# Cross-attention with a routed expert layer: straight code for the steps and the slots, and the row scaling on ScalarE instead of GpSimd

## The chip, the cores and the metric

One core of one Trainium2 chip runs the whole kernel. The metric is the device time of one execution in microseconds (us), taken as the median of several runs. Engines are called PE (TensorE), PEld (its weight loads), DVE (VectorE), ACT (ScalarE), POOL (GpSimd) and SP (SyncE) in the profile.

## The reference

The input x is 4 x 1024 tokens of width 256. It goes through cross-attention against 4 x 77 context rows, and then through a layer with a shared expert and the best two of eight routed experts:

```python
x = x + attention(layernorm(x), ctx, ctx, mask, Wq, bq, Wk, bk, Wv, bv, Wo, bo)   # 16 heads of 16
x = x + ffn(layernorm(x), ...)

# ffn: xt is 4096 x 256, E = 8 experts, K = 2 of them for each token
scores = softmax(xt @ gate_w.T)
top_vals, idx = top_k(scores, K)
weights = take_along_axis(scores, idx, axis=1)
xs = xt[:, None, :] * weights[:, :, None]          # rows scaled by their routing weight
for e in range(E):
    h = silu(xs @ w1[e].T + b1[e])
    x2 = h @ w2[e].T + b2[e]
    x3 = xs @ w3[e].T + b3[e]
    y = y + sum(x2 * x3 * (idx == e), axis=1)
z = silu(xt @ sw1.T) * (xt @ sw2.T) @ sw3.T
return y + z
```

## The kernel before

Tokens are worked on in 8 groups (g) of 512, each of 4 tiles (t) of 128 rows. The five engines have programs of their own, written by hand, and meet through semaphores; `Event.wait(engine, g)` is such a wait. Each engine's instructions run in the order in which they are written.

**Attention steps.** A step s does the attention of group s and, beside it, the output projection, the second layernorm and the routing of group s - 1, and the front (layernorm, query projection) of group s + 1. Steps -1, 0 and 1 and the last one or two are written out. The steps between are the body of a hardware loop on every engine (`Fori(2, NG - 1)`, five turns; SyncE one fewer). In a step PE makes scores for each tile, transposes probabilities (L1417), multiplies them with values (L1428), and behind them comes the query projection for the next step. VectorE's order at the end of a step: the third tile's normalising, the routing weights (wtop, L1069), the positions of the rows among their experts (`route_pos`: posA L1077, posM L1081, base, posf), the low half of qT (L1154), which the next step's scores need, and the last tile's normalising. ScalarE does the exponentials (L717), the evictions of transposed probabilities (L725), both layernorms' scaling (L732) and other evictions.

**Row scaling and scatter.** GpSimd's order in a step: the small layernorm operations of group s - 1 and s + 1 (`scale_shift`, L597 to L602), the scatter of group s - 2 (8 indirect DMAs of 128 rows, L639), the addition of the output bias to the residual rows (xr, L656), and the scaling of group s - 1 (`scale_rows`): the token numbers ids go into column D of `scaled`, two multiplications of 128 x 1024 elements (L621) write xn2 times wtop into it, and ids is raised by 512. There is one buffer `scaled`, so a scaling waits (`scat`) for the scatter before it to land. Behind the last step GpSimd scatters group 6, scales group 7 and scatters it, and then scatters tails that fill up each expert's last tile.

**Shared expert, first half.** Behind the last step PE does the shared expert of groups 0 to 3, in four parts i each (`shared_up`, `shared_down`), with group 7's projection, layernorm and gate logits among them. ScalarE's `silu(g, i)` and VectorE's `gated`, `gated_low` feed it. Eight experts' weights are loaded, split into a high part on ScalarE (`raw_high`, L769) and a low part on VectorE (`raw_low`, L1098) in the same stretch. The part that ends with group 7's routing is called "the last groups" in this document, and the stretch of groups 1 to 3 behind it "the block".

**Expert slots.** The scattered rows make 72 tiles (NT) of one expert each. A slot t takes a tile through: SyncE loads its rows xs (`load_xs`, its own loop), PE transposes them (two slots ahead), multiplies with w1 and w3 (the slot's first products, L1351 on xsT), transposes the silu of a slot before and multiplies with w2; VectorE and ScalarE evict and split; GpSimd copies the rows' numbers (yidx, L689) and scatters the result (L698). PE and VectorE read the slot's expert number from SBUF into a register (`expert_reader`). `expert_slots` writes 4 slots out, loops 8 times over 8 slots, and writes the last 6 out; at each turn three numbers are read anew. The other four groups of the shared expert and the sums end the kernel.

Of the kernel before, what the change touches and what calls it, by code (L numbers as in the profile page):

```python
# [8 lines left out]
I32 = mybir.dt.int32  # L9
U32 = mybir.dt.uint32  # L10
ALU = mybir.AluOpType
ACT = mybir.ActivationFunctionType
AX = mybir.AxisListType.X

P = 128
B, S, D = 4, 1024, 256
# [5 lines left out]
GT = 512  # L22
NG = TOK // GT
GB_B = S // GT
TT = GT // P
# [13 lines left out]
NT = (2 * TOK) // P + E  # L39
# [7 lines left out]
NX = 4  # L47
# [42 lines left out]
def xattn_ffn_kernel(nc, x, ctxT, mask, mask_rows, wq, wk, wv, wo, bq, bk, bv, bo, gate, w13, w2, b13, b2,  # L90
# [7 lines left out]
    with ExitStack() as ctx:  # L98
# [86 lines left out]
        xn2 = sb1("xn2", [P, TT, D])  # L185
# [10 lines left out]
        wtop = sb1("wtop", [P, TT, 2])  # L196
# [7 lines left out]
        ids = sb1("ids", [P, 2 * TT])  # L204
# [133 lines left out]
        def apart(eng):  # L338


            eng.nop(nofuse=True)
# [16 lines left out]
        def expert_slots(eng, slot):  # L358

            for t in range(NX):
                slot(t, t, 0, t, t == NX - 1)
            with eng.Fori(0, (NT - 2 * NX) // (2 * NX)) as r:
                for n in range(2 * NX):
                    slot(r * (2 * NX) + NX + n, n % NX, r * 2 + 1 + n // NX, n, n == 2 * NX - 1)
            for t in range(NT - NX, NT + 2):
                slot(t, t % NX, t // NX, t - (NT - NX), t >= NT - 1)

        def has(t, shift):  # L370

# [38 lines left out]
        def _(sp):  # L410
# [29 lines left out]


            steps(step)
            with sp.Fori(2, NG - 2) as s:
                step(s, True, True, True)
            step(NG - 2, True, True, True)
            step(NG - 1, True, True, False)
# [130 lines left out]
        def _(pool):  # L577
# [32 lines left out]
                            rowhead.unsqueeze(2).broadcast_to([P, HH, SK]), ALU.mult)  # L610
                last.then_inc(s_kbd, 1)

            def scale_rows(g):


                w_ok.wait(pool, g)
                scat.wait(pool, g - 1)
                apart(pool)
                nc.gpsimd.tensor_copy(scaled[:, :, D:D + 1].bitcast(I32), ids[:, :].unsqueeze(2)).then_inc(ids_ok.sem, 1)
                for k in range(2):  # L620
                    last = nc.gpsimd.tensor_tensor(scaled[:, k * TT:(k + 1) * TT, 0:D], xn2[:, :, :],  # L621
                                                   wtop[:, :, k:k + 1].broadcast_to([P, TT, D]), ALU.mult)
                last.then_inc(scaled_ok.sem, 1)
                ids_ok.wait(pool, g)
                apart(pool)
                nc.gpsimd.tensor_scalar(ids[:, :], ids[:, :], float(GT), None, ALU.add).then_inc(idsn_ok.sem, 1)
                idsn_ok.wait(pool, g)

            def scatter(g):

                pos_ok.wait(pool, g)
                scat.wait(pool, g - 1)
                apart(pool)
                nc.gpsimd.tensor_copy(posi[:, :], posf[:, :]).then_inc(posi_ok.sem, 1)
                scaled_ok.wait(pool, g)
                posi_ok.wait(pool, g)
                apart(pool)
                for i in range(2 * TT):
                    pool.indirect_dma_start(  # L639
                        xs_d, bass.IndirectOffsetOnAxis(posi[:, i:i + 1], 0), scaled[:, i, :], None,  # L640
                    ).then_inc(scat.sem, 16)

            def step(s, ffn, att, front):
                if ffn:
                    g = s - 1
                    scale_shift(g, mv2, ve2, ng2, rs2, nm2, ln2_mv, ln2_ve, ln2_rs, ln2_nm, xn2_ok)
                if front:
                    scale_shift(s + 1, mv1, ve1, ng1, rs1, nm1, ln1_mv, ln1_ve, ln1_rs, ln1_nm, xn_ok)
                if ffn and not (isinstance(g, int) and g == 0):
                    scatter(g - 1)  # L650
                if att:

                    xr_in.wait(pool, s)
                    if isinstance(s, int) and s == 0:
                        pool.wait_ge(s_bias, 16 * 4)
                    nc.gpsimd.tensor_tensor(xr[:, :, :], xr[:, :, :],  # L656
                                            bo_sb[:, :].unsqueeze(1).broadcast_to([P, TT, D]),
                                            ALU.add).then_inc(xr_ok.sem, 1)
                if isinstance(s, int) and s == 0:
                    for b in range(1, B):  # L660
                        kbd_blocks(b)
                if ffn:
                    scale_rows(g)

            steps(step)
            with pool.Fori(2, NG - 1) as s:
                step(s, True, True, True)
            step(NG - 1, True, True, False)
            scale_shift(NG - 1, mv2, ve2, ng2, rs2, nm2, ln2_mv, ln2_ve, ln2_rs, ln2_nm, xn2_ok)
            scatter(NG - 2)  # L670
            scale_rows(NG - 1)
            scatter(NG - 1)


# [32 lines left out]
        def _(act):  # L707
# [21 lines left out]
            def normalise(g, src, rs, nm, nm_ok, dst, done):  # L729
# [3 lines left out]
                                                scale=rs[:, t:t + 1])  # L733
                last.then_inc(done.sem, 1)

            def high(g, dst, banks, done, hi):
                for c in range(DC):
                    done.wait(act, g, c)
                    nc.scalar.activation(dst[:, HI, c, :], banks[c][:, :], ACT.Copy).then_inc(hi.sem, 1)
# [7 lines left out]
            def etop_exp(g):  # L747
                d_ok.wait(act, g)
                nc.scalar.activation(etop[:, :, :], dtop[:, :, :], ACT.Exp).then_inc(e_ok.sem, 1)
# [7 lines left out]
            def raw_high(k):  # L757
                if k == NW + E // 2:
                    scaled_ok.wait(act, NG - 1)
                    x1_out.wait(act, NG - 1)  # L760
                    x2t_out.wait(act, NG - 1)
                if k == NW + E - 1:
                    rows_ready(act)
                raw_in[k % 2].wait(act, k // 2)
                if k < NW:
                    to, w = sw_sb[:, HI, k, :], w_raw[:, k % 2, 0:DC * I2]
                else:
                    to, w = we_sb[:, k - NW, HI, :], w_raw[:, k % 2, :]
                nc.scalar.activation(to, w, ACT.Copy).then_inc(raw_hi.sem, 1)  # L769

            def step(s, ffn, att, front):
                if ffn:
                    high(s - 1, attnT, GB, aT_done, aT_hi)
                if att:
                    exp_tile(s, 0)
                    probT_tile(s, 0)
                    exp_tile(s, 1)
                    probT_tile(s, 1)
                if ffn:
                    x2T_done.wait(act, s - 2)  # L780
                    scaled_ok.wait(act, s - 2)
                    normalise(s - 1, x1, rs2, nm2, ln2_nm, xn2, xn2_ok)
                if att:
                    exp_tile(s, 2)
                if ffn:
                    x2t_out.wait(act, s - 2)
                    gate_done.wait(act, s - 2)
                    high(s - 1, x2T, GB, x2T_done, x2T_hi)
                if front:
                    xnT_done.wait(act, s)  # L790
                    normalise(s + 1, xa, rs1, nm1, ln1_nm, xn, xn_ok)
                if isinstance(s, int) and s == -1:
                    weights_high()
                if att:
                    probT_tile(s, 2, (0, 1))
                if ffn:
                    gate_out(s - 1)
                if att:
                    probT_tile(s, 2, (2,))
                if front:  # L800
                    q_done.wait(act, s)
                    high(s + 1, xnT, GB, xnT_done, xnT_hi)
                if att:
                    exp_tile(s, 3)
                if ffn:
                    etop_exp(s - 1)
                if att:
                    probT_tile(s, 3)
                if front:
                    s_done.wait(act, s)  # L810
                    if isinstance(s, int) and s == -1:
                        act.wait_ge(s_bias, 16 * 4)
                    for c in range(DC):
                        q_done.wait(act, s + 1, c)
                        nc.scalar.activation(qT[:, HI, c, :], GB[c][:, :], ACT.Identity,
                                             bias=bq_sb[:, c:c + 1]).then_inc(q_hi.sem, 1)
            steps(step)
            with act.Fori(2, NG - 1) as s:
                step(s, True, True, True)
            step(NG - 1, True, True, False)  # L820

# [19 lines left out]
            high(NG - 1, attnT, GB, aT_done, aT_hi)  # L841
            raw_high(2)
            silu(0, 1)
            x2T_done.wait(act, NG - 2)
            scaled_ok.wait(act, NG - 2)
            normalise(NG - 1, x1, rs2, nm2, ln2_nm, xn2, xn2_ok)
# [4 lines left out]
            silu(0, 3)  # L851
            gate_out(NG - 1)
            etop_exp(NG - 1)
            for g in range(1, NB):
                for i in range(IC):
                    silu(g, i, split_at(g, i))
# [32 lines left out]
        def _(dve):  # L889
# [278 lines left out]
            nc.vector.tensor_copy(tri_b[:, :], cst[:, C_TRI:C_TRI + P]).then_inc(s_dve0, 1)  # L1168
            chain[0] += 1
            steps(step)  # L1170
            with dve.Fori(2, NG - 1) as s:
                step(s, True, True, True)
            step(NG - 1, True, True, False)

# [165 lines left out]
        def _(pe):  # L1340
# [209 lines left out]
            pe.wait_ge(s_pool0, 7)  # L1550
            pe.wait_ge(s_dve0, 1)
            steps(step)
            with pe.Fori(2, NG - 1) as s:
                step(s, True, True, True)
            step(NG - 1, True, True, False)

# [181 lines left out]
```

## Time and profile before

| | |
|---|---|
| median of 3 runs | 713.57 us (712.74 to 715.68) |
| span of the profiled execution | 712.8 us |
| mean granted TensorE clock | 0.958 |
| PE busy | 620.6 us, 87% of the span |
| VectorE busy | 523.1 us, 73% |
| ScalarE busy | 285.3 us, 40% |
| GpSimd busy | 258.5 us, 36% |

The attention steps with the loop body run from 97.5 to 303.6 us, the last step to 337.7, the first half of the shared expert to 427.1, the expert slots to 636.5, and the rest to the end. Busy shares are averages over these; a busy PE is not PE at its peak, since a slower clock makes it busier. An idle engine costs only where another waits for it, so the timelines and the waits tell more than the shares. In the table of busy time by stretch the five busy times are those of PE, PEld, DVE, ACT and POOL, in this order. In timelines "x20" is twenty instructions taken together, and [5.52 <-DVE qT L1154] behind a line is the idle time ahead of it on its engine and the instruction that ended it.

### The profile page before, as it was taken

To read this page: it belongs to the slowest core of one execution; us is meant where nothing else is said; L and a number is where in the kernel's file an instruction comes from. 1 tells how busy PE (TensorE), PEld (TensorE's weight loads), DVE (VectorE), ACT (ScalarE), POOL (GpSimd) and SP (SyncE) were. 2 spreads that over 40 slices of the span, in tenths; PEclk is the share of its full clock that TensorE was granted. 3 is DMA by queue.
4 is the path that set the end of the run, shared out by engine and by line. 5 is a ranking of instruction groups with operands and counts; after the bars stand their busy time and mean duration, and the time that the engine had idled before them with its cause. 6 is when DMAs were issued, how large, how long until landed. Compare 5 with 4: busy or idle time off the path is not lost.

```text
span 712.8 us, 14986 instructions
## 1 busy us (share of the span) xinstructions
PE 620.6 (87%) x4016; PEld 549.6 (77%) x4017; DVE 523.1 (73%) x1186; ACT 285.3 (40%) x570; POOL 258.5 (36%) x355
## 2 busy tenths in 40 slices
PE   4799999697897969698998889898889888999995
PEld 3698888697887869687787777687778777878884
DVE  4976888787778878878468656777778777865665
ACT  3144636254361625436364343343333333422321
POOL 3036324518053451816248501433343333440000
PEclk9999999898898989988999989999999999999999
DMA  7000404114140411327397874322232323317994
GB/s 254 17 30 1 149 1 161 48 59 148 59 146 2 149 58 59 119 60 255 124 367 256 287 252 171 103 85 87 88 104 89 89 89 96 94 63 250 313 316 153
DMA packets 58950, 93.58 MB, mean 131 GB/s; under 512 B 5800, under 2 KB 48168, under 8 KB 56616
## 3 DMA queue, kind: packets, MB, share of 16 engines
q1 hardware_dynamic: 50928, 72.68, 31.3%
q0 software_dynamic: 7184, 20.10, 7.8%
q10 hardware_dynamic: 808, 0.42, 0.2%
q8 instruction: 16, 0.26, 0.1%
q14 instruction: 14, 0.11, 0.0%
HBM read 54.22 MB, written 38.96 MB: 131 GB/s over the span
## 4 chain that ended last, share of the span: by engine, by line
PE 55%; DVE 15%; issue 12%; ACT 7%; DMA 6%; POOL 2%; DVEq 1%; SPq 1%; POOLq 0%; ACTq 0%
PE ps L1351 41%; PE ps L1428 4%; PE ps L1417 3%; PE ps L1344 2%; ACT xn L732 2%; PE ps L1625 2%; PE ps L1648 2%; DVE prob L1000 2%; DMA w_raw<-in_w 2%; ACT probT L725 1%; DVE st L900 1%; ACT we_sb L769 1%; DVE mx L993 1%; DMA ys_scratch<-ye,yidx 1%; DVE gf L1207 1%
## 5 line engine op out<-in xcount | busy, mean ns | idle before, releaser
L698 POOL DMA_INDIRECT ys_scratch<-ye,yidx x72 | 70.6, 981 | 136.4 <-DMA ys_scratch<-ye,yidx 70.3
L1351 PE MATMUL ps<-we_sb,xsT 128*128 x432 | 112.6, 396 | 6.3 <-DVE xsT L1261 6.3
L1351 PE MATMUL ps<-kbd,qT 128*128 (+3 forms) x384 | 75.6, 351 | 26.8 <-DVE qT L1154 25.8
L1351 PE MATMUL ps<-x2t_sb,sw_sb 128*128 (+1 forms) x384 | 96.4, 402 | 0.9 <-DMA x2t_sb<-x2t_scratch 0.9
L1351 PEld LDWEIGHTS ps<-we_sb,xsT 128*128 128x128 f32 x432 | 76.2, 188 | 20.3 <-issue 7.9
L1351 PEld LDWEIGHTS ps<-kbd,qT 128*128 128x128 f32 x384 | 63.7, 213 | 32.5 <-issue 20.9
L1351 PEld LDWEIGHTS ps<-x2t_sb,sw_sb 128*128 128x128 f32 x384 | 72.4, 195 | 15.3 <-issue 1.1
L863 ACT ACTIVATE hT<-ps 128x256 fp32r<-128x256 f32 x72 | 27.7, 385 | 127.5 <-PE ps L1648 127.5
L1428 PE MATMUL ps<-vblk,probT 128*128 (+1 forms) x640 | 78.4, 279 | 0.0
L1428 PEld LDWEIGHTS ps<-vblk,probT 128*128 128x128 f32 x640 | 76.9, 197 | 0.9 <-DVE attn L1021 0.2
L725 ACT ACTIVATE probT<-ps 128x512 f32<-128x512 f32 (+1 forms) x96 | 46.8, 522 | 76.2 <-PE ps L1417 75.9
L639 POOL DMA_INDIRECT xs_scratch<-scaled,posi x64 | 64.4, 1006 | 23.5 <-issue 22.1
L1272 DVE TENSOR_TENSOR hb<-ps,b_sb 128x512 f32<-128x512 f32 x72 | 49.8, 691 | 28.0 <-PE ps L1351 24.2
L1351 PE MATMUL ps<-we_sb,hT 128*128 x432 | 69.4, 296 | 0.3 <-DVE hT L1278 0.3
L597 POOL TENSOR_SCALAR ve<-mv 128x4 f32<-128x4 f32 x16 | 3.7, 230 | 177.9 <-DVE mv L905 177.8
L993 DVE TENSOR_REDUCE mx<-ps 128x6 f32<-128x462 f32 (+1 forms) x96 | 53.3, 575 | 10.9 <-PE ps L1351 10.6
L1351 PEld LDWEIGHTS ps<-sw_sb,gs 128*128 128x128 f32 x384 | 50.5, 195 | 13.7 <-DVE gs L1212 7.1
L1351 PE MATMUL ps<-sw_sb,gs 128*128 128x256 f32 x384 | 53.2, 289 | 8.9 <-DVE gs L1212 8.9
L1351 PEld LDWEIGHTS ps<-we_sb,hT 128*128 128x128 f32 x432 | 56.1, 189 | 1.0 <-issue 0.5
L1000 DVE TENSOR_TENSOR prob<-ps,mx 128x462 f32<-128x462 f32 (+1 forms) x96 | 52.4, 573 | 0.0
L1417 PE MATMUL ps<-cst,prob 128*128 128x128 f32 x320 | 47.0, 278 | 4.2 <-ACT probT L725 2.4
L1207 DVE TENSOR_TENSOR gf<-ga,ps 128x512 f32<-128x512 f32 x32 | 21.9, 683 | 29.9 <-ACT ga L826 29.9
(156 smaller groups left out, 1080.0 us busy)
## 6 DMA issues: line engine op xcount, KB each, us to landing
xs<-xs_scratch SPq DMA_DIRECT2D x72, 130.0 KB, 2.1
x2t_scratch<-x2T SPq DMA_DIRECT2D x8, 1024.0 KB, 4.1
x2t_sb<-x2t_scratch SPq DMA_DIRECT2D x8, 1024.0 KB, 7.4
xa<-in_x SPq DMA_DIRECT2D x8, 512.0 KB, 4.6
xr<-in_x SPq DMA_DIRECT2D x8, 512.0 KB, 4.5
x_scratch<-x SPq DMA_DIRECT2D x8, 512.0 KB, 3.2
x_sb<-x_scratch SPq DMA_DIRECT2D x8, 512.0 KB, 6.5
w_raw<-in_w SPq DMA_DIRECT2D x8, 512.0 KB, 5.8
```

Of the source, the lines that this page charges most:

```text
L639: pool.indirect_dma_start(xs_d, bass.IndirectOffsetOnAxis(posi[:, i:i + 1], 0), scaled[:, i, :], None,).then_inc(scat.sem, 16)
L698: pool.indirect_dma_start(ys_d, bass.IndirectOffsetOnAxis(yidx[:, j:j + 1], 0), ye[:, j, :], None).then_inc(y_out[j].sem, 16)
L725: nc.scalar.activation(probT[:, 4 * j:4 * j + n, :], PTB[(3 * t + j) % 2][:, 0:n * P].rearrange("p (c t) -> p c t", t=P), ACT.Copy).then_i ...
L732: last = nc.scalar.activation(dst[:, t, :], src[:, t, :], ACT.Identity, bias=nm[:, t:t + 1], scale=rs[:, t:t + 1])
L863: nc.scalar.activation(hT[:, (j + 1) % 2, HI], ps[4 + (j + 1) % 2][:, 0:HID].rearrange("p (c t) -> p c t", t=P), ACT.Copy).then_inc(hT_hi. ...
L993: nc.vector.reduce_max(mx[:, h0:h1], SB[j][:, 0:(h1 - h0) * SK].rearrange("p (h k) -> p h k", k=SK), axis=AX).then_inc(mx_done.sem, 1)
L1000: nc.vector.tensor_tensor(pr[:, h0:h1, :], SB[j][:, 0:(h1 - h0) * SK].rearrange("p (h k) -> p h k", k=SK), mx[:, h0:h1].unsqueeze(2).broad ...
L1207: nc.vector.tensor_tensor(gf[:, i % 2, :], ga[:, i % 2, :], ps[2 * (i % 2) + 1][:, :], ALU.mult).then_inc(gf_ok.sem, 1)
L1272: nc.vector.tensor_tensor(hb[:, j, :], ps[2 + j % 2][:, :], b13_sb[:, e, :].rearrange("p a n -> p (a n)"), ALU.add).then_inc(hb_ok.sem, 1)
L1351: ins = nc.tensor.matmul(o, lhsT(a), rhs(b), start=first and n == 0, stop=last and n == len(PASSES) - 1, **kw)
L1417: last = nc.tensor.transpose(PTB[(3 * t + j) % 2][:, (ch % 4) * P:(ch % 4 + 1) * P], prob[:, t % 2, ch * P:(ch + 1) * P], ident)
L1428: last = nc.tensor.matmul(PVB[:, c0:c0 + VN], probT[:, ch, :], vblk[:, b, ch, :].rearrange("p a n -> p (a n)"), start=(ch == 0), stop=(ch ...
```

## The change

Two things are changed. The loops over attention steps (all five engines) and over expert slots (PE, VectorE, ScalarE, GpSimd) become straight code; in the slots an expert number is then read once for each slot. And the multiplications of `scale_rows` go from GpSimd to ScalarE: eight activations (Copy with a scale per row) of 128 x 256 for a group. In step s ScalarE scales group s - 2, a tile's pair at a time: behind the first exponential, behind the first eviction of tile 0, behind the second exponential and behind the first eviction of tile 1. Groups 6 and 7 are scaled behind the last step, group 7 behind `etop_exp`. ScalarE takes over the waits for wtop and for the scatter before. GpSimd keeps ids: their copy and their raising now stand in `scatter`, between the conversion of the positions and the indirect DMAs.

```diff
-            for t in range(NX):
-                slot(t, t, 0, t, t == NX - 1)
-            with eng.Fori(0, (NT - 2 * NX) // (2 * NX)) as r:
-                for n in range(2 * NX):
-                    slot(r * (2 * NX) + NX + n, n % NX, r * 2 + 1 + n // NX, n, n == 2 * NX - 1)
-            for t in range(NT - NX, NT + 2):
-                slot(t, t % NX, t // NX, t - (NT - NX), t >= NT - 1)
+            for t in range(NT + 2):
+                slot(t, t % NX, t // NX, t, t >= NT - 1)
...
-            with pool.Fori(2, NG - 1) as s:
+            for s in range(2, NG - 1):
                 step(s, True, True, True)
...
-            def scale_rows(g):
-                w_ok.wait(pool, g)
+            def scatter(g):
+                pos_ok.wait(pool, g)
                 scat.wait(pool, g - 1)
                 apart(pool)
+                nc.gpsimd.tensor_copy(posi[:, :], posf[:, :]).then_inc(posi_ok.sem, 1)
                 nc.gpsimd.tensor_copy(scaled[:, :, D:D + 1].bitcast(I32), ids[:, :].unsqueeze(2)).then_inc(ids_ok.sem, 1)
-                for k in range(2):
-                    last = nc.gpsimd.tensor_tensor(scaled[:, k * TT:(k + 1) * TT, 0:D], xn2[:, :, :],
-                                                   wtop[:, :, k:k + 1].broadcast_to([P, TT, D]), ALU.mult)
-                last.then_inc(scaled_ok.sem, 1)
                 ids_ok.wait(pool, g)
                 apart(pool)
                 nc.gpsimd.tensor_scalar(ids[:, :], ids[:, :], float(GT), None, ALU.add).then_inc(idsn_ok.sem, 1)
                 idsn_ok.wait(pool, g)
-            def scatter(g):
-                pos_ok.wait(pool, g)
-                scat.wait(pool, g - 1)
-                apart(pool)
-                nc.gpsimd.tensor_copy(posi[:, :], posf[:, :]).then_inc(posi_ok.sem, 1)
                 scaled_ok.wait(pool, g)
...
+            def scale_rows(g, tiles):
+                if tiles[0] == 0:
+                    w_ok.wait(act, g)
+                    scat.wait(act, g - 1)
+                for t in tiles:
+                    for k in range(2):
+                        last = nc.scalar.activation(scaled[:, k * TT + t, 0:D], xn2[:, t, :], ACT.Copy,
+                                                    scale=wtop[:, t, k:k + 1])
+                if tiles[-1] == TT - 1:
+                    last.then_inc(scaled_ok.sem, 1)
...
             silu(0, 1)
+            scale_rows(NG - 2, (0, 1, 2, 3))
             x2T_done.wait(act, NG - 2)
...
             etop_exp(NG - 1)
+            scale_rows(NG - 1, (0, 1, 2, 3))
             for g in range(1, NB):
                 for i in range(IC):
                     silu(g, i, split_at(g, i))
```

## Rows read from the trace of the kernel before

**Rows 1.** busy by stretch, steps 1, 2, 3, 6: length, busy (instructions), clock, DMA

```profile
62.40:97.50 35.10, 32.43 (x252) 29.81 (x250) 28.66 (x84) 18.90 (x34) 11.76 (x15) 1.00 0.23 76
97.50:137.70 40.20, 32.35 (x249) 29.80 (x250) 33.52 (x83) 18.90 (x34) 17.63 (x22) 0.99 0.27 93
137.70:179.70 42.00, 35.95 (x249) 34.14 (x249) 32.48 (x83) 18.91 (x34) 17.60 (x22) 0.87 0.26 88
...
262.50:303.60 41.10, 33.78 (x249) 31.62 (x249) 33.20 (x82) 18.86 (x34) 17.58 (x22) 0.92 0.21 77
```

**Rows 2.** timeline, end of step 2: start us, us, engine, instruction, idle before

```profile
129.33 6.51 DVE L1081 TENSOR_TENSOR posM<-onehot,posA 128x64 f32<-128x64 f32 x1
129.57 2.36 POOL L656 TENSOR_TENSOR xr<-xr,bo_sb 128x1024 f32<-128x1024 f32 x1
...
129.81 2.37 PE L1428 MATMUL ps<-vblk,probT 128*128 x20
132.02 3.74 POOL L621 TENSOR_TENSOR scaled<-xn,wtop 128x1024 f32<-128x1024 f32 x2
...
137.70 1.52 PE L1351 MATMUL ps<-kbd,qT 128*128 x3 [5.52 <-DVE qT L1154]
```

**Rows 3.** one tile's instructions, posM: duration ns min/median/max, first and last start

```profile
L1081 DVE TENSOR_TENSOR posM<-onehot,posA x8: 225/5364/6514, 94.3 to 372.4; 128x64 f32<-128x64 f32 x8
```

**Rows 4.** busy time by stretch, PE alone, after that wait (clock behind the count)

```profile
139.00:141.00 2.00, 2.00 (x10) 0.50 0.00 0
```

**Rows 5.** timeline of PE in the expert slots: the slots' first products

```profile
435.69 1.55 PE L1351 MATMUL ps<-we_sb,xsT 128*128 x6
...
484.02 1.65 PE L1351 MATMUL ps<-we_sb,xsT 128*128 x6 [0.78 <-DVE xsT L1261]
...
488.26 1.56 PE L1351 MATMUL ps<-we_sb,xsT 128*128 x6
...
490.80 1.55 PE L1351 MATMUL ps<-we_sb,xsT 128*128 x6
...
622.84 1.65 PE L1351 MATMUL ps<-we_sb,xsT 128*128 x6 [0.53 <-DVE xsT L1261]
...
626.51 1.53 PE L1351 MATMUL ps<-we_sb,xsT 128*128 x6
...
629.03 1.55 PE L1351 MATMUL ps<-we_sb,xsT 128*128 x6
```

**Rows 6.** groups by line and tile: count, busy us, mean ns, idle before

```profile
L863 ACT ACTIVATE hT<-ps 128x256 fp32r<-128x256 f32 x72 | 27.7, 385 | 127.5 <-PE ps L1648 127.5
...
L732 ACT ACTIVATE xn<-x,nm,rs 128x256 f32<-128x256 f32 x32 | 16.5, 588 | 5.8 <-POOL nm L602 5.8
...
L626 POOL TENSOR_SCALAR ids<-ids 128x8 f32<-128x8 f32 x8 | 3.5, 435 | 0.0
```

**Rows 7.** timeline of ScalarE in step 2

```profile
106.55 1.09 ACT L725 ACTIVATE probT<-ps 128x512 f32<-128x512 f32 x2 [3.53 <-PE ps L1417]
...
118.56 2.08 ACT L732 ACTIVATE xn<-xa,nm,rs 128x256 f32<-128x256 f32 x4 [1.33 <-POOL nm L602]
```

**Rows 8.** timeline of all engines around groups 6 and 7, behind the last step

```profile
354.96 2.07 ACT L732 ACTIVATE xn<-x,nm,rs 128x256 f32<-128x256 f32 x4 [5.77 <-POOL nm L602]
...
364.75 1.28 ACT L826 ACT_TABLE_LOAD   x1
...
367.15 0.60 ACT L826 ACTIVATE ga<-ps 128x512 f32<-128x512 f32 x1 [1.11 <-PE ps L1351]
...
371.34 1.59 PE L1351 MATMUL ps<-sw_sb,gs 128*128 128x256 f32 x12
...
372.64 0.20 POOL L619 CAST scaled<-ids 128x8 int32<-128x8 f32 x1 [6.87 <-DMA xs_scratch<-scaled,posi]
...
411.53 2.92 PE L1351 MATMUL ps<-sw_sb,gs 128*128 128x256 f32 x12 [3.65 <-DVE gs L1212]
```

**Rows 9.** timeline of PE's weight loads in a slot behind a turn

```profile
495.03 0.20 PEld L1625 LDWEIGHTS ps<-cst,xs 128*128 128x128 f32 x2 [0.17 <-DMA xs<-xs_scratch]
```

More of the change, by code:

```diff
@@ L442, in _ @@
             steps(step)
-            with sp.Fori(2, NG - 2) as s:
+            for s in range(2, NG - 2):
                 step(s, True, True, True)
@@ L611, in kbd_blocks @@
                 last.then_inc(s_kbd, 1)
-            def scale_rows(g):
-                w_ok.wait(pool, g)
-                scat.wait(pool, g - 1)
-                apart(pool)
-                nc.gpsimd.tensor_copy(scaled[:, :, D:D + 1].bitcast(I32), ids[:, :].unsqueeze(2)).then_inc(ids_ok.sem, 1)
-                for k in range(2):
-                    last = nc.gpsimd.tensor_tensor(scaled[:, k * TT:(k + 1) * TT, 0:D], xn2[:, :, :],
-                                                   wtop[:, :, k:k + 1].broadcast_to([P, TT, D]), ALU.mult)
-                last.then_inc(scaled_ok.sem, 1)
[L624 to L627, printed above, removed]
             def scatter(g):
@@ L634, in scatter @@
                 nc.gpsimd.tensor_copy(posi[:, :], posf[:, :]).then_inc(posi_ok.sem, 1)
+                nc.gpsimd.tensor_copy(scaled[:, :, D:D + 1].bitcast(I32), ids[:, :].unsqueeze(2)).then_inc(ids_ok.sem, 1)
+                ids_ok.wait(pool, g)
+                apart(pool)
+                nc.gpsimd.tensor_scalar(ids[:, :], ids[:, :], float(GT), None, ALU.add).then_inc(idsn_ok.sem, 1)
+                idsn_ok.wait(pool, g)
                 scaled_ok.wait(pool, g)
@@ L661, in step @@
                         kbd_blocks(b)
-                if ffn:
-                    scale_rows(g)
             steps(step)
-            with pool.Fori(2, NG - 1) as s:
+            for s in range(2, NG - 1):
                 step(s, True, True, True)
@@ L670, in _ @@
             scatter(NG - 2)
-            scale_rows(NG - 1)
             scatter(NG - 1)
@@ L759, in raw_high @@
                     scaled_ok.wait(act, NG - 1)
+                    scat.wait(act, NG - 1)
                     x1_out.wait(act, NG - 1)
@@ L773, in step @@
                     high(s - 1, attnT, GB, aT_done, aT_hi)
+                behind = ffn and not (isinstance(s, int) and s == 1)
                 if att:
                     exp_tile(s, 0)
-                    probT_tile(s, 0)
-                    exp_tile(s, 1)
-                    probT_tile(s, 1)
+                    if behind:
+                        scale_rows(s - 2, (0,))
+                    probT_tile(s, 0, (0,))
+                    if behind:
+                        scale_rows(s - 2, (1,))
+                    probT_tile(s, 0, (1, 2))
+                    exp_tile(s, 1)
+                    if behind:
+                        scale_rows(s - 2, (2,))
+                    probT_tile(s, 1, (0,))
+                    if behind:
+                        scale_rows(s - 2, (3,))
+                    probT_tile(s, 1, (1, 2))
                 if ffn:
@@ L817, in _ @@
             steps(step)
-            with act.Fori(2, NG - 1) as s:
+            for s in range(2, NG - 1):
                 step(s, True, True, True)
@@ L1170, in _ @@
             steps(step)
-            with dve.Fori(2, NG - 1) as s:
+            for s in range(2, NG - 1):
                 step(s, True, True, True)
@@ L1552, in _ @@
             steps(step)
-            with pe.Fori(2, NG - 1) as s:
+            for s in range(2, NG - 1):
                 step(s, True, True, True)
```

## The prediction

> **What bounds the kernel now.** First the table of busy time by stretch [rows 1]. Step 1, which is straight code, takes 35.1 us with 32.43 us of PE busy. Steps 2 to 6 are the loop: 97.5 to 303.6, 206.1 us in all, 41.2 each (the first two and the last of the five are in rows 1), with the same PE instructions, and from step 3 on a lower granted clock. So a step of the loop has 6 us that step 1 hasn't. The timeline at the end of step 2 shows where [rows 2]. VectorE's posM (L1081, 64 elements) starts at 129.33 and lasts 6.51 us, until GpSimd has done xr (L656) and scaled (L621, to 135.76). PE's last values product (L1428) ends at 129.81 + 2.37 = 132.18; the next scores start at 137.70, when VectorE, past posM, has made qT. Over its eight executions posM takes 0.23 to 6.51 us, median 5.36 [rows 3]. So the wait of 5.52 us on PE comes from GpSimd's row scaling, and the loop's branch lies under it.
>
> The wait has a second price. After it the granted clock reads 0.50, that is 1.2 of 2.4 GHz [rows 4], and step 3, with as many matmuls as step 2, takes 42.0 instead of 40.2 us [rows 1].
>
> In the expert slots PE is the bound: inside an iteration of that loop two first products are 490.80 - 488.26 = 2.54 us apart. At each turn of the loop PE has a gap of 0.78 us ahead of the slot's products and another behind them, and the slot takes 488.26 - 484.02 = 4.24 us [rows 5].
>
> **The change, part by part.** *Steps 1 to 7.* GpSimd no longer runs L621. If posM then takes its 0.23 us, qT is there 1.9 us after it (now 137.70 less 135.84, where posM ends), at 129.56 + 1.9 = 131.5, ahead of PE's 132.18. A step then lasts as long as PE's work, 132.18 - 97.5 = 34.7 us; five take 173.5 instead of 206.1: -32.6. Step 1 loses its small wait, -0.4, and step 7 starts at full clock; of the 1.8 us that step 3 lost I give it 1.3 back. Sum -34.3.
>
> This needs posM to be through before xr, which stays on GpSimd. xr starts 129.57 - 129.33 = 0.24 us after posM, and posM is caught all the same [rows 2]. The change puts the copy and the addition of ids, each with a wait for GpSimd's own result, ahead of the scatters, and so ahead of xr. The addition takes 0.44 us [rows 6], the copy about half; so xr comes 0.4 to 0.9 us later, I take 0.6. Nothing like it is put ahead of posM. xr then starts 0.8 us behind posM, and I take posM as free; if it isn't, it ends with xr (first rival).
>
> *The scaling on ScalarE.* Eight activations of 128x256 a step. Such an activation takes 385 ns here without an operand per row and 588 ns with two [rows 6]; these have one, I take 480: 3.8 us a step, from 3.1 to 4.7. The pair behind the first exp lies in a wait of 3.53 us [rows 7]; the second delays only an eviction that PE reads last. The pairs of tiles 2 and 3 push the normalising of xn2 back by some 0.9 us, and PE's transposes with it. The chain of the step doesn't pass there: it goes over GpSimd's nm to the normalising of xn at 118.56, ahead of which ScalarE idles 1.33 us [rows 7], and 0.4 of that is left. So 0.1 a step, within the 34.7; with that cover gone, 1 us a step. ScalarE's new wait on scat is there for a scatter of the step before, landed long since.
>
> *The last groups, where the change loses.* The scaling of group 6 falls into 5.77 us in which ScalarE waits for GpSimd [rows 8]: nothing. That of group 7 stands behind etop and ahead of the next block's first silu, and waits for the scatter of group 6. GpSimd has that wait now: it gets past it at 372.64, after 6.87 us of idle [rows 8]. ScalarE would stand there from 366 to 373.2 (0.6 later, as above) with its silus and weight splits behind it. Then come 3.8 us of scaling and the load of the Silu table, 1.28 us, which now runs at 364.75 while nothing waits: ga at 378.3 instead of 367.15. PE does what is already fed; the products at 371.34 need gs from this ga, so they come about 10 us later. I add 2 us for the clock behind such a wait (rows 1 and 4), and take off 3: this block now loses 3.65 us to a late weight load at 411.53 [rows 8], which has more time then, and a VectorE split no longer meets L621. Sum +9. Bounds: +5 if that wait and its slow clock go altogether, +13 if they stay and the scatter lands 2 us later. The scatter of group 7 and the tails move back by 5 us, PE by 10, so they stay covered.
>
> *The expert slots.* From the first product of slot 4 (435.69) to that of slot 68 (622.84) there are 64 slots in 187.15 us, 2.92 each, and slot 68, at the loop's exit, takes 626.51 - 622.84 = 3.67 [rows 5]. In straight code each is to take 2.54: 64 x 0.385 = 24.6, and 1.1 for slot 68, less 0.7 for the row loads of the first slots: -25. Bounds: -26, and -20 if the row loads set the pace. They run in a chain of three slots (copy of the index on GpSimd, load, transposes), which behind a turn is 0.17 us too slow for PE [rows 9]; were it so throughout, and a little worse, a slot would take 2.61. SyncE's own loop over the loads stays as it is.
>
> The sum is made against the profiled execution: 712.8 - 34.3 + 9 - 25 = 662.5 us of span. The median of the runs, 713.57, is 0.8 above that span: 663.3, so I say 663.
>
> **The rivals.** *xr still catches posM.* Then posM ends with xr, 2.36 us after xr's start; PE waits 2 us a step and 1.3 go to the clock. Five steps at 3.4 are +17: 680. For it: the margin rests on 0.6 us of small operations, and the state holds itself, since a slower clock late in a step brings posM nearer to xr's end. Against it: GpSimd runs in order, and each operation ahead of xr widens the margin. The Trainium skill, "SBUF — State Buffer", section "Who interferes with whom", says that a VectorE instruction with two SBUF inputs and a GpSimd instruction that reads SBUF exclude each other for a whole instruction. By that rule xr is a blocker that the change leaves in place, and this rival is what comes of it. The trace agrees: posM, which has two, takes 6.51 us beside 0.23.
>
> *The row loads set the pace of the slots*: 2.61 instead of 2.54, +5, so 668.
>
> *ScalarE becomes the bound of a step.* With its whole 3.8 us on the chain in six steps: +23, so 686. Against it: the waits ahead of its evictions [rows 7].
>
> *Straight code isn't fetched in time: slower than before.* There are 56 more copies of a slot and four of a step. The nearest row is slot 68, the first of code that hadn't run yet: 3.67 us [rows 5]. If every slot paid like it, the 64 would take 235 us instead of 187: 712.8 + 48 - 25 = 736. It decides from 3.3 us a slot on, where the 25 us of the steps and the last groups are used up. Against it: slot 69, straight code too, takes 629.03 - 626.51 = 2.52 us [rows 5], and step 1 is the shortest step. A mild form, in which the slots gain nothing, gives 687.
>
> **How the numbers follow.** The forecast, 657 to 669 by its bounds (two of them rarely come together): 0.58. xr catches posM, 680: 0.22. Row loads, 668: 0.08. ScalarE or mild fetching, some 687: 0.07. Fetching in earnest: 0.05. The range takes in the first three with some room: 655 to 684. About 0.5% is what a measurement of this kernel can tell from no change. Faster by more: 0.94; within: 0.01; slower: 0.05.
>
> **What would show it.** Right: posM at 0.23 us in steps 1 to 6 and no PE wait ahead of the scores; steps of 34.7 us at a granted clock of 1.00; slots of 2.54 us without the two gaps of a turn; a ScalarE idle ahead of the last group's scaled that ends with the scatter's landing, and a PE wait of 10 us close behind. Wrong: posM of 2 us or more; loads of xs that end PE's waits in the slots; PE gaps put down to issue in straight code; no long PE wait behind the last etop, which would make the loss of 9 us too large.

## The result and the profile after

The changed kernel takes 685.39 us (median of 4 runs, 680.22 to 687.43) where the kernel before takes 714.62 us beside it: a ratio of 0.959, with a 95% interval of 0.954 to 0.964. The forecast was 663, with a range up to 684. The change is worth 29 us, not 50. The profiled execution has a span of 678.4 us at a mean clock of 0.976; it is the fastest of the four (680.22 us), so its stretches show some 5 us less loss than the median.

Busy time of each engine, its share of the span and its instructions, from the page of the changed kernel:

```profile
PE 609.7 (90%) x4016; PEld 540.5 (80%) x4016; DVE 505.4 (75%) x1185; ACT 310.3 (46%) x634; POOL 228.4 (34%) x339
```

ScalarE has 25 us more than before and GpSimd 30 us less, as the change says. The next table is that of [rows 1], the busy time by stretch, for steps 1 to 6 of the changed kernel (length, then busy time of PE, PEld, DVE, ACT and POOL with their instructions, granted clock, DMA share, GB/s).

```profile
62.67:97.15 34.48, 32.17 (x252) 29.73 (x251) 27.39 (x82) 18.89 (x34) 7.56 (x11) 1.00 0.23 77
97.15:131.72 34.57, 32.48 (x252) 29.89 (x251) 27.48 (x82) 21.95 (x42) 13.26 (x20) 1.00 0.33 108
131.72:168.38 36.66, 32.72 (x251) 29.94 (x250) 30.55 (x83) 21.95 (x42) 14.58 (x21) 1.00 0.30 102
168.38:204.96 36.58, 32.63 (x249) 29.87 (x250) 30.39 (x83) 21.95 (x42) 13.89 (x20) 1.00 0.30 102
204.96:242.77 37.81, 33.92 (x249) 31.38 (x249) 30.40 (x83) 21.95 (x42) 13.88 (x20) 0.95 0.29 98
242.77:280.64 37.87, 33.93 (x249) 31.29 (x249) 30.41 (x83) 21.95 (x42) 13.90 (x20) 0.96 0.24 85
```

Steps 1 and 2 take 34.5 and 34.6 us (forecast 34.7). Steps 3 to 6 take 36.6 to 37.9, and the last two of them have a lower clock. In [rows 3] posM took 5.4 us in the median; now it takes 3.1 us in the four steps from 3 on and 0.22 us in the other four executions, so that the median lies between (view of one tile's instructions, ns min/median/max):

```profile
L1088 DVE TENSOR_TENSOR posM<-onehot,posA x8: 224/1652/3104, 94.5 to 358.0; 128x64 f32<-128x64 f32 x8
```

The timeline of the end of step 2 (posM free) and of step 3 (posM held), which answers to [rows 2]; the columns are start, length, engine, line, and the idle time ahead with what ended it:

```profile
129.06 0.96 POOL L623 DMA_INDIRECT xs_scratch<-scaled,posi  x1 [0.30 <-issue]
129.09 0.23 DVE L1088 TENSOR_TENSOR posM<-onehot,posA 128x64 f32<-128x64 f32 x1
...
130.04 2.37 POOL L640 TENSOR_TENSOR xr<-xr,bo_sb 128x1024 f32<-128x1024 f32 x1
...
163.32 0.96 POOL L623 DMA_INDIRECT xs_scratch<-scaled,posi  x1 [0.30 <-issue]
...
163.67 3.09 DVE L1088 TENSOR_TENSOR posM<-onehot,posA 128x64 f32<-128x64 f32 x1
...
164.31 2.36 POOL L640 TENSOR_TENSOR xr<-xr,bo_sb 128x1024 f32<-128x1024 f32 x1
...
168.38 2.07 PE L1358 MATMUL ps<-kbd,qT 128*128 128x462 f32 x12 [1.85 <-DVE qT L1161]
```

In step 3 xr starts 0.64 us behind posM, and posM ends with it all the same; PE's scores wait 1.85 us for qT. In step 2 xr starts 0.95 us behind and posM takes 0.23.

The last groups, as in [rows 8] (timeline of all engines): ScalarE idles 8.62 us until the scatter of group 6 has landed, scales, loads the table, and PE waits 9.65 us for what comes out of it.

```profile
348.15 3.30 ACT L724 ACTIVATE scaled<-xn,wtop 128x256 f32<-128x256 f32 x8 [8.62 <-DMA xs_scratch<-scaled,posi]
351.47 1.28 ACT L831 ACT_TABLE_LOAD   x1
352.76 0.60 ACT L831 ACTIVATE ga<-ps 128x512 f32<-128x512 f32 x1
...
355.93 0.58 PE L1358 MATMUL ps<-sw_sb,gs 128*128 128x256 f32 x1 [9.65 <-DVE gs L1219]
```

The slots, as [rows 5] and [rows 9]: the two gaps of a turn are gone, and at most slots the first products are 2.54 us apart. But PE now waits for row loads; the waits from the first slot's product (410.54) to the shared expert behind the slots (602.16) show 7.5 us ahead of the loading of xs into PE (us in total, times, longest):

```profile
PEld ps L1632 <- DMA xs<-xs_scratch: 7.5, 10, 2.7
PE ps L1632 <- DMA xs<-xs_scratch: 5.0, 5, 2.4
```

Four stretches tell where the time went. Their borders are the first scores of step 7, the first product of slot 0 and the first product of the shared expert behind the slots, read from PE's timeline (us):

| profiled execution of | start of step 7 | to the first slot | slots | the rest | span |
|---|---|---|---|---|---|
| the kernel before | 303.7 | 123.5 | 209.4 | 76.3 | 712.8 |
| forecast of the change | 270.7 | 131.2 | 184.4 | 76.3 | 662.5 |
| the changed kernel | 280.6 | 129.9 | 191.6 | 76.2 | 678.4 |

So the steps miss by 9.9 us and the slots by 7.2, and the last groups are 1.3 better than said.

### The profile page after: what moved, and what is told of

Read it like the earlier page. It is cut to its first block, busy times and chain, and to the rows that moved or that the text cites. A ratio compares the mean times of both kernels' runs of the same rounds, so it can differ in the third digit from the quotient of the medians.

```text
span 678.4 us, 13789 instructions
## 1 busy us (share of the span) xinstructions
PE 609.7 (90%) x4016; PEld 540.5 (80%) x4016; DVE 505.4 (75%) x1185; ACT 310.3 (46%) x634; POOL 228.4 (34%) x339
## 4 chain that ended last, share of the span: by engine, by line
PE 44%; DVE 17%; DMA 14%; issue 10%; ACT 8%; POOL 4%; SPq 1%; DVEq 0%; POOLq 0%; ACTq 0%
PE ps L1358 32%; DMA ys_scratch<-ye,yidx 8%; PE ps L1435 5%; PE ps L1424 3%; DMA xs<-xs_scratch 3%; DVE prob L1007 3%; DVE mx L1000 2%; DVE st L907 2%; DMA w_raw<-in_w 2%; DVE attnT L923 2%; ACT xn L713 1%; ACT probT L706 1%; ACT prob L698 1%; PE ps L1632 1%; POOL xs_scratch L623 1%
## 5 line engine op out<-in xcount | busy, mean ns | idle before, releaser
L1358 PE MATMUL ps<-kbd,qT 128*128 128x308 f32 (+2 forms) x384 | 71.3, 334 | 9.3 <-DVE qT L1161 7.9
L1435 PE MATMUL ps<-vblk,probT 128*128 128x102 f32 x640 | 78.9, 279 | 0.0
L1358 PEld LDWEIGHTS ps<-kbd,qT 128*128 128x128 f32 x384 | 58.6, 198 | 16.6 <-DVE qT L1161 8.8
```

The costliest lines, as they stand in the source:

```text
L1358: ins = nc.tensor.matmul(o, lhsT(a), rhs(b), start=first and n == 0, stop=last and n == len(PASSES) - 1, **kw)
L1435: last = nc.tensor.matmul(PVB[:, c0:c0 + VN], probT[:, ch, :], vblk[:, b, ch, :].rearrange("p a n -> p (a n)"), start=(ch == 0), stop=(ch ...
```

## The experiments

Each kernel has its own profile. First the changed kernel again, and its three losses mended one by one, all on one chip.

**The changed kernel again.**

> The changed kernel once more, to see in a second profile what is steady in it. If posM's hold in steps 3 to 6 is a matter of margins, the same 3.1 us in four steps or more (step 2, free in the first profile, may be caught too: 3 us more). If GpSimd's two gaps of 2.9 us in the expert slots, 102 us apart, belong to the code, they stand at the same two slots again; if they are chance, elsewhere. Time 680 to 688.

Measured: 685.05 us (680.71 to 687.12), ratio 0.957 [0.950, 0.964]. Profiled span 683.6; start of step 7 at 281.8, then 131.7 to the first slot, 193.9 for the slots. Again posM is free in steps 1 and 2 and takes 3.09 us in steps 3 to 6, so that is steady. GpSimd's two gaps in the slots stand at the same places again: 2.71 us (2.94 in the first profile) ahead of the copy of row numbers behind the third write of results, and 2.98 us in both ahead of the 42nd write (below). This execution (685.41 us) lies near the median: its steps miss the forecast by 11.1 us, the last groups by 0.5 and the slots by 9.5. The slots' length is what varies: over all kernels here with straight slots and this row loading it lies between 191.6 and 198.2 us.

**xr behind posf.**

```diff
                     xr_in.wait(pool, s)
+                    if ffn:
+                        pos_ok.wait(pool, s - 1)
```

> GpSimd's addition to xr waits until VectorE has made posf in the same step, so that it can't start before posM is done; the scatters stay ahead of it. Theory 1 (xr, started 0.65 us behind posM's recorded start, holds posM): posM takes 0.23 us in all eight executions, PE's waits of 1.85 us ahead of the scores go, steps 3 to 6 take 34.6 us instead of 36.6 to 37.9, and the time falls by 10 us or a little more, to 668 to 670 of span. Theory 2 (the last scatter, which starts before posM, holds it): posM still takes as long as that scatter lasts, 0.5 to 0.9 us, and steps take 35. Theory 3 (posM isn't what the scores wait for): no change.

Measured: 676.38 us, ratio 0.945 [0.939, 0.951]. All eight executions of posM take 0.22 to 0.23 us; step 7 starts at 271.1 instead of 281.8 (forecast: 270.7). The time fell by 8.7 us and not by the 10 or more of theory 1; the slots of this profile take 198.2 us. From this kernel's timeline of step 4 (GpSimd and VectorE):

```profile
199.03 0.96 POOL L623 DMA_INDIRECT xs_scratch<-scaled,posi  x1 [0.30 <-issue]
...
199.38 0.23 DVE L1090 TENSOR_TENSOR posM<-onehot,posA 128x64 f32<-128x64 f32 x1
...
200.02 2.37 POOL L642 TENSOR_TENSOR xr<-xr,bo_sb 128x1024 f32<-128x1024 f32 x1
```

posM starts 0.35 us behind the last scatter, as in the changed kernel's step 3, and isn't held. So the scatter is innocent; xr holds posM, and does so from some time ahead of its recorded start (here it can't, since it still waits for posf, though it is recorded 0.64 us behind posM as well).

**The last group's scaling later.**

```diff
             etop_exp(NG - 1)
-            scale_rows(NG - 1, (0, 1, 2, 3))
             for g in range(1, NB):
                 for i in range(IC):
                     silu(g, i, split_at(g, i))
+                    if g == 1 and i == 0:
+                        scale_rows(NG - 1, (0, 1, 2, 3))
```

> The scaling of the last group's rows stands behind the first silu of the next shared expert group instead of ahead of it. Theory 1 (the wait for the scatter of group 6 and the scaling, with the silus queued behind, cost the 6 us by which the last groups became longer): ScalarE's idle of 8.6 us shrinks to under 3, PE's wait of 9.7 us behind the last etop goes, and the time falls by 5 to 8 us. Theory 2 (the wait only moves to the second silu, since the scatter lands when it lands): PE waits 4 to 6 us one product later, and the time falls by 0 to 3 us.

Measured: 679.02 us, ratio 0.949 [0.941, 0.958]. From step 7 to the first slot 123.9 us, as in the kernel before (123.5), against 129.9 and 131.7 in the two profiles of the changed kernel. PE's longest wait for gs from step 7 to the slots goes from 9.7 to 3.9 us. ScalarE's wait ahead of the scaling is 3.07 us (its timeline), a little over the 3 that theory 1 allowed:

```profile
350.87 3.31 ACT L724 ACTIVATE scaled<-xn,wtop 128x256 f32<-128x256 f32 x8 [3.07 <-DMA xs_scratch<-scaled,posi]
```

So the term of the last groups was of the right kind and size, and it could be had back by moving one line.

**Row numbers a slot earlier.** With twice the columns, the copy of a tile's row numbers is made one slot earlier, and waits for the landing of an older write; the run doesn't tell the two apart.

```diff
-        yidx = sb3("yidx", [P, NX], I32)
+        yidx = sb3("yidx", [P, 2 * NX], I32)
...
-                y_out[j].wait(pool, i - 1)
+                y_out[j].wait(pool, i - 2)
...
-                if has(t, 2):
-                    row_ids(t + 2, (j + 2) % NX, i + (j + 2) // NX)
+                if has(t, 3):
+                    row_ids(t + 3, (j + 3) % NX, i + (j + 3) // NX)
```

> GpSimd copies the row numbers of a tile one slot earlier (twice the columns for them), so that the load of the next rows into that buffer can start some 2.5 us sooner. Theory 1 (GpSimd's gaps of 2.9 us and slow copies push the row loads, whose chain has no room): PE's waits for xs (5.0 us in its products, 7.5 us by its weight loads) go or fall under 2 us, the slots take 184 to 186 us from the first product to the next block instead of 191.6, and the time falls by 6 to 8 us. Theory 2 (the loads themselves land late, or SyncE issues them late): at least half of the waits stay, and the time falls by under 4 us.

Measured: 676.62 us, ratio 0.944 [0.937, 0.950]. In the profiled execution step 1 starts only at 68.6 us instead of 62.7, so only its slots are read: 183.74 us, where 184.4 were forecast, and no wait of PE for xs.

Next the change taken apart, and all three mended.

**The slots alone** (`expert_slots` as changed, all else as before).

> The kernel before with the expert slots alone in straight code. Theory 1 (the turns of the slots' loop cost 25 us, and row loads with no room take 7 to 14 of them back): the slots take 192 to 198 us from the first product to the next block instead of 209.4, everything ahead of them stays, and the time falls by 11 to 18 us. Theory 2 (a part of the slots' gain hangs on what comes ahead of them): under 8 us or over 22.

Measured: 701.07 us, ratio 0.982 [0.978, 0.985]. Slots 195.3 us, everything ahead of them as before: 13.6 us faster.

**The steps alone** (the five loops over steps written out, all else as before).

> The kernel before with the attention steps alone in straight code; GpSimd still scales the rows. Theory 1 (posM waits for GpSimd's scaling, and the loop's branch lies under that wait): posM still takes 5 us and more in steps 2 to 6, steps still take 40 to 42 us, and the time changes by less than 4 us. Theory 2 (the branch itself costs the 6 us a step): steps of 35 to 36 us and a time lower by 20 us or more.

Measured: 713.91 us, ratio 1.000 [0.996, 1.004]. posM still takes 5.27 to 6.43 us in steps 2 to 6, and step 7 starts at 304.2. So the loop's branch costs nothing there.

**The scaling alone** (the changed kernel with all loops put back).

> The changed kernel with all its loops put back, so that only the scaling is moved from GpSimd to ScalarE. Theory 1 (the scaling on GpSimd made the steps long): steps 2 to 6 take 36 to 38 us (posM 3 us behind xr, and now the loop's branch on the path as well), the last groups lose 6 us, the slots stay at 209, and the time falls by 8 to 16 us. Theory 2 (straight code is what shortens the steps): steps of 40 us and a time higher by 3 to 6 us, the loss of the last groups alone.

Measured: 688.96 us, ratio 0.964 [0.961, 0.966]: 25.7 us faster, far more than either theory said. posM is free in all executions, and steps 2 to 6 take 34.45 to 34.6 us *in the loop*; the last groups lose 8.0 us (131.5), the slots stay at 209.2.

Its timeline at the end of step 3:

```profile
163.39 0.23 DVE L1093 TENSOR_TENSOR posM<-onehot,posA 128x64 f32<-128x64 f32 x1
...
164.09 2.37 POOL L645 TENSOR_TENSOR xr<-xr,bo_sb 128x1024 f32<-128x1024 f32 x1
```

Here xr starts 0.70 us behind posM. The gains of the three parts, 25.7 + 0.7 + 13.6, make 40.0 us; the change gives 29.2. By this sum the missing 11 us are the steps': straight code for them, worth nothing by itself, costs some 10 us once the scaling has gone, since posM is then held (tested below).

**All three mended.** The three diffs above together.

> The changed kernel with xr's addition behind posf, the last group's scaling behind the next silu, and the row numbers copied a slot earlier. If the three losses are separate, the gains add up: 8.7, 6.0 and 8.4 us off 685.1, so 662 us, about what was predicted for the change itself. If they overlap (a later stage takes back what an earlier one gives), 668 us or more.

Measured: 658.11 us (657.08 to 658.55), ratio 0.920 [0.917, 0.923], the fastest kernel here, 27 us below the change. Span 656.1; step 7 at 272.0, then 124.2, 183.7 and 76.2. One by one the edits gave 8.7, 6.0 and 8.4 us, 23.1 in all; together they give 26.9, so the losses are separate. A part of the first two gains went into the slots: in those two profiles the slots took 198.2 and 197.6 us, where the changed kernel has 191.6 and 193.9. These are all of PE's waits in its slots (us in total, times, longest), none of them for xs:

```profile
PE ps L1659 <- ACT hs L881: 0.4, 1, 0.4
PE ps L1362 <- DVE hT L1289: 0.3, 1, 0.3
```

And its timeline around GpSimd's 42nd write of results, with PE's first products:

```profile
508.87 1.55 PE L1362 MATMUL ps<-we_sb,xsT 128*128 x6
...
510.11 0.98 POOL L682 DMA_INDIRECT ys_scratch<-ye,yidx  x1 [2.98 <-issue]
...
511.41 1.55 PE L1362 MATMUL ps<-we_sb,xsT 128*128 x6
...
513.95 1.55 PE L1362 MATMUL ps<-we_sb,xsT 128*128 x6
```

GpSimd still pauses for 2.98 us, and PE goes on in steps of 2.54. In the changed kernel the same pause, ahead of the same write, reaches PE a little later (timeline):

```profile
529.02 0.98 POOL L679 DMA_INDIRECT ys_scratch<-ye,yidx  x1 [2.98 <-issue]
...
533.37 0.44 PE L1632 MATMUL ps<-cst,xs 128*128 128x128 f32 x2 [1.28 <-DMA xs<-xs_scratch]
```

The last question was why the straight steps hold posM and the loop doesn't.

**Empty instructions ahead of xr** (two, and eight in a second kernel, on GpSimd between the last scatter and xr in the changed kernel).

```diff
+                    for _ in range(2):
+                        apart(pool)
                     nc.gpsimd.tensor_tensor(xr[:, :, :], xr[:, :, :],
```

> The changed kernel with two empty instructions on GpSimd between the last scatter and xr's addition. So far posM was held in every step where xr started 0.62 to 0.65 us behind it, and free where xr started 0.70 us or more behind it. Theory 1 (xr's hold on VectorE's memory access begins a fixed 0.65 to 0.70 us ahead of its recorded start): if two empty instructions delay xr by 0.07 us or more, posM takes 0.23 us in steps 3 to 6, and the time falls by 8 to 10 us; if they delay it by less, nothing changes. Theory 2 (what matters is that xr lies queued behind the scatter, whatever its start): posM is held for 3.1 us or a little more.

> The same with eight empty instructions. Theory 1: xr starts at least 0.75 us behind posM, posM takes 0.23 us in all steps, steps of 34.6 us, and the time falls by 8 to 10 us to some 676. Theory 2: posM is held until xr ends, as long as now plus the delay, and the time stays or rises by 1 us.

Measured: 687.73 us, ratio 0.966 [0.963, 0.969], and 686.69, ratio 0.963 [0.959, 0.968]. Neither moved xr: it still follows the scatter, and starts 0.62 to 0.64 and 0.66 to 0.67 us behind posM in steps 3 to 6, with posM at 3.1 us. So they don't tell the two theories apart; they only push the largest distance at which posM was held to 0.67 us.

**The loop of the steps put back** in the changed kernel, slots straight.

> The changed kernel with the loop of the attention steps put back on all five engines; expert slots straight, scaling on ScalarE. Theory 1 (straight steps cost 10 us, since xr then starts 0.05 to 0.1 us nearer to posM and holds it): posM free in all steps, with xr 0.70 us or more behind it, steps of 34.5 us, and a time of 674 to 678 where the change has 685. Theory 2 (the parts add up otherwise: the straight steps bring something): 685 or more.

Measured: 677.42 us, ratio 0.951 [0.948, 0.954]. posM is free in every step, xr 0.72 us or more behind it, and step 7 starts at 270.6, as theory 1 has it. The shift between the two is small and on both sides: in step 4, counted from GpSimd's nm, posM starts at 11.01 us in the loop and at 11.08 in the straight code, xr at 11.77 and at 11.70.

**The same in the mended kernel.**

> The kernel with the three losses mended (658 us) and the attention steps' loop put back. Theory 1 (where nothing holds posM, straight code of the steps is worth nothing, as the loop's branch lies beside PE's work): 657 to 660. Theory 2 (each turn of that loop costs PE what a turn of the slots' loop did, 1 to 2 us): 663 to 668.

Measured: 661.19 us, ratio 0.928 [0.925, 0.931], a little above theory 1 and below theory 2. In the profile steps 2 to 6 take 173.97 us in the loop and 173.52 straight; the rest of the difference lies behind the steps (125.7 against 124.2 to the first slot), where the code is the same. So where nothing holds posM, the straight steps are worth half a microsecond; where the other 2.5 us come from is open.

**posM later, in the loop.** In the kernel with the steps' loop, the addition to base (0.15 us) goes ahead of posM.

```diff
+                nc.vector.tensor_tensor(base[:, :], base[:, :], ranks[:, TT * E:(TT + 1) * E],
+                                        ALU.add).then_inc(base_ok.sem, 1)
                 nc.vector.tensor_tensor(posM[:, :, :, :], onehot[:, :, :, :],
                                         posA[:, :, :].unsqueeze(1).broadcast_to([P, 2, TT, E]),
                                         ALU.mult).then_inc(route.sem, 1)
-                nc.vector.tensor_tensor(base[:, :], base[:, :], ranks[:, TT * E:(TT + 1) * E],
-                                        ALU.add).then_inc(base_ok.sem, 1)
```

> The changed kernel with the steps' loop put back (677 us, posM free), and VectorE's small addition to base (0.15 us) ahead of posM instead of behind it, so that posM starts some 0.15 us later against xr. Theory 1 (posM is held wherever xr starts less than about 0.68 us behind it): xr starts 0.57 to 0.62 us behind posM, posM takes 3.0 us in steps 3 to 6, and the time rises by 8 to 10 us, to some 686. Theory 2 (it is the straight code itself that does it): posM stays at 0.23 us and the time at 677.

**xr later, in the straight code.** In the changed kernel one more small copy on GpSimd goes ahead of the scatters.

```diff
                 apart(pool)
+                nc.gpsimd.tensor_copy(spare[:, :], posf[:, :])
                 nc.gpsimd.tensor_copy(posi[:, :], posf[:, :]).then_inc(posi_ok.sem, 1)
```

> The changed kernel, straight steps, with one more small copy on GpSimd (0.14 us, into a tile that nobody reads) ahead of the scatters, so that scatters and xr start that much later against posM. Theory 1: xr starts 0.75 us or more behind posM, posM takes 0.23 us in all steps, steps take 34.6 us, and the time falls by 8 to 10 us to some 676. Theory 2 (it is the straight code itself): posM is held for 3.1 us or more, and the time stays at 685.

Measured: the first 684.34 us, ratio 0.956 [0.951, 0.962]; the second 676.3 us, ratio 0.944 [0.939, 0.950]. Each changed sides: step 7 starts at 282.1 instead of 270.6 us in the first, and at 272.2 instead of 280.6 in the second. The timelines at the end of step 3, first of the loop with posM later:

```profile
163.44 0.16 DVE L1088 TENSOR_TENSOR base<-base,ps 128x8 f32<-128x8 f32 x1
163.52 3.07 DVE L1090 TENSOR_TENSOR posM<-onehot,posA 128x64 f32<-128x64 f32 x1
164.14 2.36 POOL L640 TENSOR_TENSOR xr<-xr,bo_sb 128x1024 f32<-128x1024 f32 x1
```

then of the straight code with xr later:

```profile
163.72 0.22 DVE L1090 TENSOR_TENSOR posM<-onehot,posA 128x64 f32<-128x64 f32 x1
...
164.48 2.36 POOL L642 TENSOR_TENSOR xr<-xr,bo_sb 128x1024 f32<-128x1024 f32 x1
```

With xr 0.62 us behind posM, posM takes 3.07; with xr 0.76 behind, 0.22. Steps 3 to 5 of the second take 34.5 to 34.6 us. (In its step 6 posM comes late and meets xr already running; that one step takes 36.7.) A copy that nobody reads makes the changed kernel some 9 us faster, and an addition that only changes places brings the loop's kernel from 677 to 684 us.

## Why the prediction missed

**What held.** The straight slots do take 2.54 us each, and the slots do come to 183.7 us (forecast 184.4) once the row loads have room. The steps do come to 34.5 us and step 7 starts at 269.5 to 272.6 us (forecast 270.7) in all the kernels here with posM free. The branch of the steps' loop does lie beside other work. ScalarE's eight activations take 496 ns each (I took 480) and lengthen no step; where they cost, at group 7, the time to the first slot is 129.9 to 133.6 us in the kernels that keep that order (forecast 131.2).

```profile
L724 ACT ACTIVATE scaled<-xn,wtop 128x256 f32<-128x256 f32 x64 | 28.1, 496 | 8.6 <-DMA xs_scratch<-scaled,posi 8.6
```

**The step that failed first** was "xr then starts 0.8 us behind posM, and I take posM as free". The distance is 0.62 to 0.65 us in steps 3 to 6. The 0.8 was 0.24 us as read in [rows 2] and 0.6 for the ids operations. The 0.6 was nearly right: from nm to xr it is 11.69 to 11.71 us in steps 3 to 6, where the kernel before has 11.13 or 11.14, so these operations cost 0.57. The 0.24 failed: it was read in step 2 alone, the first turn, where xr comes 0.1 us later behind nm (11.24). In steps 5 and 6 of the same trace xr starts only 0.12 and 0.13 us behind posM (timeline of the kernel before, end of step 6):

```profile
295.61 6.42 DVE L1081 TENSOR_TENSOR posM<-onehot,posA 128x64 f32<-128x64 f32 x1
295.74 2.38 POOL L656 TENSOR_TENSOR xr<-xr,bo_sb 128x1024 f32<-128x1024 f32 x1
```

Straight code then takes off another 0.06 us, since posM stands 11.05 to 11.08 us behind nm instead of 11.00 or 11.01. In step 2, for which the sum was made, xr is 0.95 us behind and posM is free.

The prediction also had no row for how much is enough; it knew only that 0.24 was not. A recorded start is not where the hold begins: over all these kernels posM was held wherever xr started up to 0.67 us behind it, unless xr had to wait for posf, and was free from 0.70 us on. So 0.8 would have been enough, and 0.63 was not. This is the first rival; I priced it at 17 us (five steps at 3.4), and it cost 10: four steps, 1.85 us of waiting each, and some 2.5 us for the clock in two of them.

The Trainium skill, "SBUF — State Buffer", section "Who interferes with whom", adds to the rule that the prediction used that the order of issue decides which of the two blocks. The runs agree so far as a shift of 0.1 to 0.15 us, in either direction, decided whether posM was held, but the order of the recorded starts was the same in both cases. The Trainium skill, "Perfetto Trace Analysis", section "Summary: the profiler window per engine type", says that on VectorE and ScalarE the recorded interval leaves out the start of an instruction's reading. By that, posM's own reading begins ahead of its recorded start too, which makes the lead of xr's hold larger still; no run shows what gives xr this lead.

**The second** was "Bounds: -26, and -20 if the row loads set the pace", with a chance of 0.08 and 2.61 us a slot. They did cost time, 191.62 / 72 = 2.66 us a slot in the mean and up to 198.2 / 72 = 2.75, but not as a steady pace: in the first profile most slots take 2.54 us, and eleven behind the second take 2.7 to 5.2. The price of [rows 9], 0.17 us, was that of an undisturbed chain; where the chain has no room, disturbances of GpSimd reach PE as well. Two were large: PE's waits of 2.43 us at 428.4 and 1.28 us at 533.4, behind GpSimd's pauses of 2.94 us (early in the slots, gone in the kernel whose row numbers are copied a slot earlier) and 2.98 us.

**The third** was in the chances: I counted these two rivals as alternatives, though nothing ties one to the other. Both together, at my own prices, give 662.5 + 17 + 5 = 684.5 us, 685.3 with what lies around the span; 685.4 was measured. The range ended at 684. That the sum meets the measurement is partly luck: in the profile near the median the two cost 11.1 and 9.5 us, not 17 and 5.

**What fell without costing anything:** straight code that isn't fetched in time. The slots' straight code runs at 2.54 us, and GpSimd's pause ahead of the 42nd write stands in the kernel before, too, where the slots are a loop (2.70 us).

## What to carry to other kernels

When an edit removes one holder of a shared resource, take the next one on the list as holding it too, until a run shows that the distance is enough: here 0.67 us was not, for an operation of 0.23 us, as recorded starts did not give the order. Read such a margin in every step or turn, not in one. Where margins are that small, make the order a dependence (here xr behind posf, 9 us) instead of leaving it to timing, for even code that does nothing, or a loop written out, will move it across. And rivals that don't exclude one another must be added up before the range is drawn.

## What the runs showed that was not expected

Straight code made a kernel slower without running any slower itself: with the scaling on ScalarE and straight slots the steps' loop gives 677.4 us and straight steps 685.

GpSimd pauses for 2.4 to 3.2 us ahead of its 42nd write of results in all sixteen profiles, in loops (the kernel before, at 556.30) as in straight code, though some of these kernels come to that write 46 us earlier than others. So it goes with the count of the write, and not with the time or with loops; what makes it is not shown. The line of the kernel before, from GpSimd's timeline:

```profile
556.30 0.98 POOL L698 DMA_INDIRECT ys_scratch<-ye,yidx  x1 [2.70 <-issue]
```
